# A graph attention layer: all chunks of x issued first in the opening's DMA queue

**Profiler page.** How to read it: one execution, slowest core, us unless ns; L and a number is a source line. 1 busy time by engine, 2 the same in 40 slices (tenths; PEclk the granted TensorE clock), 3 DMA queues, 4 the chain that set the end, 5 groups by cost and what they waited for, 6 DMA issues and landing times.

```text
span 653.3 us, 21092 instructions
## 1 busy us (share of the span) xinstructions
PE 538.6 (82%) x8419; PEld 523.1 (80%) x8419; DVE 566.3 (87%) x974; ACT 547.0 (84%) x992; POOL 76.7 (12%) x60
## 2 busy tenths in 40 slices
PE   3957334799979979997999799988999799996991
PEld 3745234799979979987999799988999799996991
DVE  3457799788798999989998999899989998989984
ACT  1455799687889997999799979997999799989962
POOL 2545588100000000000000000000000000001000
PEclk9978858799999989999899989998999899998996
DMA  7999622548488989898989877998799869621000
GB/s 258 203 325 251 187 44 58 157 124 221 100 219 193 179 156 219 181 177 170 203 204 193 167 196 209 188 182 183 179 194 218 168 167 199 128 38 42 27 2 32
DMA packets 122440, 106.82 MB, mean 164 GB/s; under 512 B 72656, under 2 KB 85456, under 8 KB 122352
## 3 DMA queue, kind: packets, MB, share of 16 engines
q1 hardware_dynamic: 118128, 101.28, 69.3%
q10 hardware_dynamic: 4224, 4.19, 2.0%
HBM read 84.41 MB, written 4.26 MB: 136 GB/s over the span
## 4 chain that ended last, share of the span: by engine, by line
issue 83%; DVE 6%; PE 4%; DMA 2%; SPq 2%; POOL 2%; ACT 1%; POOLq 0%; DVEq 0%
DVE store_parts L793 3%; PE acc L421 3%; POOL store_parts L349 1%; DMA bits<-in_x 1%; SPq L220 1%; PE tb L395 1%; DVE adj_by L600 1%; DMA mask<-adj_by 1%; DVE bits L637 1%; DVE wmax L744 1%; SPq L211 1%; ACT y L498 0%; DVE mask L726 0%; ACT y L526 0%; POOL rstd L333 0%
## 5 line engine op out<-in xcount | busy, mean ns | idle before, releaser
L382 PE MATMUL acc<-store_parts,bits 128*128 128x130 f16 x8192 | 490.4, 225 | 71.0 <-issue 31.4
L382 PEld LDWEIGHTS acc<-store_parts,bits 128*128 128x128 fp8e4 x8192 | 484.6, 100 | 76.7 <-issue 76.7
L468 ACT ACTIVATE sgn<-slb,slr 128x512 int8<-128x512 f32 x674 | 427.9, 720 | 4.7 <-ACT y L498 4.7
L637 DVE SCALAR_TENSOR_TENSOR bits<-sgn,mask 128x1024 uint32<-128x1024 uint32 x128 | 157.0, 1226 | 31.5 <-ACT sgn L468 19.8
L623 DVE TENSOR_SCALAR sgn<-slb,nsr 128x512 uint8<-128x512 f32 x286 | 123.4, 481 | 0.0
L600 DVE TENSOR_SCALAR adj_by<-adj_in 128x2048 uint8<-128x2048 int32 x64 | 81.2, 1268 | 11.4 <-DMA mask<-adj_by 9.9
L643 DVE TENSOR_SCALAR bits<-bits 128x1024 uint32<-128x1024 uint32 x128 | 90.2, 704 | 0.3
L333 POOL TENSOR_TENSOR rstd<-var,half 128x4 f32<-128x4 f32 x8 | 9.7, 1212 | 520.8 <-DVE var L700 520.8
L483 ACT ACTIVATE scratch<-acc,cn 128x130 f32<-128x130 f32 x128 | 46.0, 362 | 18.7 <-PE acc L382 15.4
L454 ACT ACTIVATE sgn<-slb,slr 128x512 int8<-128x512 f32 x64 | 40.5, 707 | 0.0
L492 ACT ACTIVATE y<-y 128x1024 f32<-128x1024 f32 (+2 forms) x9 | 8.7, 962 | 33.5 <-DVE y L673 33.5
(11 more groups left out here) (66 smaller groups left out, 150.4 us busy)
## 6 DMA issues: line engine op xcount, KB each, us to landing
adj_in<-in_adj SPq DMA_DIRECT2D x128, 512.0 KB, 5.0
slb<-sl_rows SPq DMA_DIRECT2D x32, 256.0 KB, 4.6
bits<-in_x SPq DMA_DIRECT2D x8, 512.0 KB, 6.6
xin<-in_x SPq DMA_DIRECT2D x8, 512.0 KB, 4.0
out<-y ACTq DMA_DIRECT2D x8, 512.0 KB, 3.3
mask<-adj_by SPq DMA_TRANSPOSE x128, 5.2
wext<-in_L_gnn_W SPq DMA_DIRECT2D x1, 256.0 KB, 2.8
mask<-in_L_gnn_a_l SPq DMA_DIRECT2D x1, 128.0 KB, 3.5
```

What stands on the lines that cost most here:

```text
L382: last = nc.tensor.matmul(acc[:, bank, col:col + PW], by[i][:, q, b, s, :], parts[:, QB * k + q, b, h, i, :], start=first, stop=final, ski ...
L468: last = nc.scalar.activation(to[:, q, b, :], slb[:, h, :], ACT.Sign, bias=slr[:, QB * k + q, b, H + h:H + h + 1])
L637: nc.vector.scalar_tensor_tensor(out=pairs[k][1], in0=sgn[:, k, :], scalar=FLIP, in1=m, op0=ALU.bitwise_xor, op1=ALU.bitwise_and).then_inc ...
```

**Old kernel.**

| | us |
|---|---|
| median of 3 runs | 654.44 (653.19 to 656.05) |
| profiled execution, its own time | 655.04 |
| its span in the trace | 653.3 |
| DVE busy in the span | 566.3 |
| ACT busy in the span | 547.0 |
| PE busy in the span | 538.6 |
| POOL busy in the span | 76.7 |

**Computes.**

```python
def layer(H, A, W, a_l, a_r):
    n = H.shape[0]
    mask = A + jnp.eye(n, dtype=A.dtype) > 0
    Wh = (H @ W).reshape(n, 4, 64)
    sl = jnp.einsum('nhd,hd->nh', Wh, a_l)
    sr = jnp.einsum('nhd,hd->nh', Wh, a_r)
    e = jax.nn.leaky_relu(sl[:, :, None] + sr.T[None, :, :], negative_slope=0.2)
    e = jnp.where(mask[:, None, :], e, -jnp.inf)
    alpha = jnp.nan_to_num(jax.nn.softmax(e, axis=2), nan=0.0)
    out = jnp.einsum('nhm,mhd->nhd', alpha, Wh).reshape(n, 256)
    return jax.nn.elu(out)
x = _layernorm(x + layer(x, adj, W, a_l, a_r), axis=-1)
```

**Change tried.** Chunks 2 to 7 of x are issued right after adjacency tile (0, 0) and before tile (0, 1). Before, tile (0, 1) came first, then chunks 2 and 3, and chunks 4 to 7 were issued one in each of the first four turns of the loop, after the transposing transfers of that turn.

```diff
             load_x(0)
             load_x(1)
             load_adj(0, 0)
+            for q in range(2, NB):
+                load_x(q)
             load_adj(0, 1)
-            load_x(2)
-            load_x(3)
             for q in range(NB):
                 load_adj(*divmod(q + 2, NB))
                 turn_mask(0, q)
-                if q + 4 < NB:
-                    load_x(q + 4)
                 sp.wait_ge(rows_copied, q + 1)
                 sp.dma_start(sl_rows[:, q * BLK:(q + 1) * BLK], rows[:, q % 2, :]).then_inc(rows_stored[q % 2], 16)
                 if q == 0:
```

**Estimate beforehand.** The prediction took the DMA queue to limit the opening, its turned tiles gating VectorE, then VectorE and TensorE to pace it. A cost of 4.1 less 1.4 us gave +2.7, carried to the end: 657.1 us, range 653.0 to 661.0.

**Effect.** The kernel needs nearly the same time, 0.50% more.

The changed kernel takes 657.79 us (median of 6 runs, 657.43 to 658.46) against 654.91 us for the kernel before (6 runs on the same chip). The ratio is 1.0050 with a 95% interval of 1.0036 to 1.0064: slower by about half a per cent. The medians are 2.9 us apart; the ratio is not their plain quotient, which is 1.0044. The profiled execution took 657.43 us with a span of 655.6 us and a mean granted clock of 0.931 (before: 655.04 us, 653.3 us and 0.934).

The account below looks back on a forecast made before the run.

Parts of the forecast that it names:

- The chances: Whole kernel: faster by over 0.5% 0.08, within 0.5% 0.54, slower by over 0.5% 0.38.
- Earlier chunks end no wait: Opening: PE waits for x only once, for chunk 0, 9.2 us, so bringing chunks earlier ends no wait.
- The sum, +2.7 us: At the fifth conversion: 4.1 us lost to chunks ahead, less 1.4 us for chunk 5, balance +2.7 us.
- its two terms: Chunks 5 to 7 ahead of the first store of rows cost 4.1 us; chunk 5 gone before the third turn returns 1.4.
- The path that the loss takes: Opening: chunks 5 to 7 delay the first store of rows, which gates slb's loads and then the second turn; 4.1 us.
- Tile (0, 1) lands late and VectorE stalls: Opening: tile (0,1) lands about 23.5 us where it was wanted at 19.7, so VectorE stalls there too.
- Chunks 6 and 7, taken out of the later loop, return nothing: Behind the fifth conversion VectorE's own work binds, so taking chunks 6 and 7 out there returns nothing.
- The shift is carried to the end: Later loop: paced by the engines, not the opening's queue, so the +2.7 us shift is expected to last to the end.
- The way to the other side: Opening: looser queue order or SyncE's earlier freedom lands the second turn as before, saving 2 us: 652.4 us; no separate chance.

**Why the prediction held, and where its account was off.**

**The main cause.** The forecast was 657.1 us, range 653.0 to 661.0; the kernel took 657.79. (Conversion n is VectorE's conversion of tile (0, n - 1) to bytes, turn n the transposing transfers of that tile, and conversion n + 2 waits for turn n.) The change puts two chunks of x, numbers 6 and 7, 1.05 MB, ahead of the third transposing transfer in SyncE's one queue. VectorE's fifth conversion of an adjacency tile waits for that transfer and is the last one that waits for the queue; it moved from 43.84 to 47.05 us, and the kernel from 654.91 to 657.79 us. With these two chunks left where they were and all the others issued early, the ratio was 1.0003 (0.9985 to 1.0022); with tile (0, 1) first and all chunks behind it, these two among them, it was 1.0054. With these two alone moved, from behind the third transfer to ahead of it, it was 1.0050 (1.0026 to 1.0074), as for the whole change; the medians of that run are 2.1 us apart, so that they bring a loss by themselves is shown, and that they bring all of it only to within 1.5 us.

**The chances.** "Within 0.5%" had 0.54 and "slower by over 0.5%" 0.38. The ratio of 1.0050 lies on the border of the two, so it decides between them no more than its interval does.

**Earlier chunks end no wait: right.** TensorE's only wait for x is that for chunk 0, 9.2 us before and 9.3 us after.

**The sum, +2.7 us, against +2.9 us measured: right in size, but not as its two terms were explained.** It said that chunks 5 to 7 ahead of the first store of rows and of the second turn cost 4.1 us, and that chunk 5, gone from between the second and the third turn, gives 1.4 us back. The difference of the two is exactly chunks 6 and 7, the bytes that crossed the third turn. That is why it came out, though the prediction never names these two as the cost and says of them that they return nothing. Measured on the change itself, the loads of slb were issued 4.5 us later (28.88 against 24.39 us), the fourth conversion ran 3.5 us later, and of that only 0.3 us was given back up to the fifth. With chunks 6 and 7 left in the loop and chunk 5 issued early, the terms could be read cleanly: +1.40 us at the fourth conversion and -0.15 us at the fifth, a full return of a chunk's transfer.

**The path that the loss takes: here the account was wrong.** The prediction led the delay through the first store of rows and the second turn to the fourth conversion. When the changed kernel was made to issue its second turn 5.05 us earlier, by taking the wait for that store out of its way, the fourth conversion came at 35.73 us, earlier than in the kernel before, and the time stayed at 1.0044. When the second turn was left as in the kernel before and the two chunks were put behind it, the fourth conversion was on time (38.13 us), the fifth came at 46.41, and the loss was still there. The second turn is not on the path of the loss; what stands ahead of the third is.

**Tile (0, 1) lands late and VectorE stalls: right, and rightly in no term of the sum, though the prediction gave no reason for that.** It was foreseen at about 23.5 us and came at 25.1, for a stall of 5.81 us. With the tile ahead of the chunks the stall was gone and the ratio was 1.0054 (1.0033 to 1.0075). The stall took the place of idle time that VectorE has anyway on the way to its fourth conversion. It stood idle just before conversions 2, 3 and 4 for 5.81, 0.22 and 5.79 us in the changed kernel, 11.8 in all, and with the tile first for 0, 4.53 and 10.27 us, 14.8 in all; in the kernel before it was 8.12 us, all before the fourth.

**Chunks 6 and 7, taken out of the later loop, return nothing: right.** Behind the fifth conversion no conversion of the opening waits for a transfer, before or after.

**The shift is carried to the end: right on the whole.** In the pair of profiles it is 3.2 us at the fifth conversion, 3.0 us at the end of the opening, and 2.4 us in the profiled executions; 2.9 us in the medians. In all seven profiled executions, the experiments' too, what follows the end of the opening takes 581.5 to 582.3 us, so the later loop neither adds to the shift nor takes from it beyond that. In between it wanders by more than a microsecond (see below).

**The way to the other side: it didn't come about.** The prediction allowed that SyncE, with less to issue in the loop, would start its turns sooner and save 2 us. SyncE had no such freedom: the six chunks took 9.55 us to issue, against 0.43 to 0.60 us for a chunk where the queue had room, so it was held at the start instead of in the loop. And where the second turn did start earlier than in the kernel before, at 27.51 us against 28.42, with the loads of slb behind it, nothing was saved.

The Trainium skill, page "DMA: Bandwidth & Descriptors", section "Queues, rings and completion order", says that each DMA engine takes the descriptors of one issuer's ring in ring order. The trace agrees: one chunk more ahead of the second turn moved the conversion behind it by 1.4 us, two more ahead of the third turn by 2.6 us. The same section warns that writes may complete out of order; no run here shows that.

**What to carry to other kernels.**

Loading early what nobody is waiting for isn't free when everything goes through one saturated queue: here half a megabyte put ahead of a transfer that gates an engine delayed it by 1.4 us, and a whole one by 2.6. To price such a change, find the last transfer that gates the compute engines and count only the bytes that cross that point; moves that stay on one side of it came out at nothing here, to within 2 us, however large a stall they made or removed in the profile. A new stall of 5.8 us had no price that could be measured, because VectorE had 8 us of idle time on the way to the gate. And where a chain of waits names a releaser that the program doesn't wait for, the program decides.

**What the runs showed of the hardware.**

- The same conversion (128x2048 int32 to uint8 on VectorE) took 1.23 us alone, but 2.16 us in the kernel before and 2.50 us in the changed one, where it began while GpSimd computed its two products of a chunk. The first product took 1.90 us in both kernels, and the second 2.88 us instead of 1.90. The conversion ended 1.1 us after the end of the product that had been running when it began, in both kernels, and also in the run with the loads of slb issued one turn later, where it met only the end of the second product (1.87 us). So in these rows the conversion waits until the running product is done, and the next product is held by 1.0 us meanwhile. With chunks 6 and 7 alone moved the conversion began after both products, took 1.23 us again, and so took back 0.9 of its 2.57 us of delay. The products of the changed kernel, on GpSimd's timeline:

```profile
46.56 4.74 POOL L338 TENSOR_TENSOR store_parts<-y,near 128x1024 f32<-128x1024 f32 x2 [5.50 <-ACT near L527]
```

  The two took 3.76 us where nothing held them. The conversion is not the only instruction that does: 4.76 us are also shown at 61.27 us, beside two other instructions of VectorE (L635 and L641). The Trainium skill, page "GPSIMD Engine Reference", section "Specifications", says that GpSimd shares its SBUF interfaces with VectorE, with contention for VectorE's instructions in a 2-port perf mode or with two SBUF inputs. The trace agrees that they contend; in which mode the conversion ran, no run here shows.

- A stretch of TensorE at its lower clock, 1.2 GHz (0.50 granted), moves the opening by about a microsecond. The 16 matmuls of one chunk took 3.73 us at full clock and 4.89 us in the changed kernel at 68.46 us, where the clock of 67.5 to 70 us was 0.50; in the kernel before the same matmuls took 3.80 us at a clock of 1.00. In both kernels the engine had stood idle for 2.37 us shortly before. Both kernels have such places, at different points (in the kernel before 4.40 us at 53.35 us, with 0.56 from 52.5 to 55 us), so the shift between the two traces (read at the copy of the scores, L734 before and L732 after) goes 3.55, 1.88 and 2.98 us at chunks 4, 5 and 7. A single profile can't resolve a term of 1 us at the end of this opening, and the intervals over 12 runs resolve about 1.5 us.

- Issue of a transfer takes longer when much stands in the queue: the two transposing transfers of one tile took 2.6 us to issue at 42.54 us in the kernel before, and 5.6 us behind the early chunks.
